# The first nine tiles of a fused gated block, written as straight lists per engine

## The diff under test

Every stage becomes a function of its tile (do_x_scored(i) and so on). Steps 0 to 8 of the pipeline are replaced on each of the four engines by a list of such calls in a new order; steps 9 to 20 keep the loop and its order, and the steps behind them are lists in the old order. Tile 1's cross scores and probabilities lie in b_sh instead of x_sh; tile 0's keys of self-attention are projected into ps_t instead of ps_q. Waits that the new order needs are added (early, and the ones between calls), the scaled gains and biases tg_g and tg_b are made later on VectorE, and the constants are loaded in two parts, with tile 0's context ahead of the cross-attention weights. The number of tiles, the instructions for each and their shapes stay.

```diff
+        def early(eng, product, value, tile):
+
+            if tile < 4:
+                done(eng, product, value)
+
+        def x_buffer(tile):
+
+            return b_sh if tile == 1 else x_sh
+
+        def k_bank(tile):
+
+            return ps_t if tile == 0 else ps_q
+
...
         def landed(eng, sems, tile, each=1):
 
-            eng.wait_ge(sems[tile % INB], 16 * each * (tile // INB + 1))
+            first = 1 if sems is cm_ins and tile % INB == 0 else 0
+            eng.wait_ge(sems[tile % INB], 16 * (each * (tile // INB + 1) - first))
...
             sp.dma_start(x_in[:, 0, :], x_t[0:P]).then_inc(x_ins[0], 16)
-            sp.dma_start(cst[:, :], consts).then_inc(cst_in, 16)
+            sp.dma_start(ident, consts[:, C_ID:C_ID + P]).then_inc(cst_in, 16)
+            sp.dma_start(c_in[:, 0, :], c_t[0:P]).then_inc(cst_in, 16)
             for j, w in enumerate((xwq, xwk, xwv)):
                 sp.dma_start(xw[:, j, :], w).then_inc(xw_in, 16)
-            sp.dma_start(c_in[:, 0, :], c_t[0:P]).then_inc(cm_ins[0], 16)
+            sp.dma_start(cst[:, P:C_END], consts[:, P:C_END]).then_inc(bqk_in, 16)
             for j, v in enumerate((xbq, xbk)):
                 sp.dma_start(bqk[:, j:j + 1], v.rearrange("(d a) -> d a", a=1)).then_inc(bqk_in, 16)
             for h in range(2):
...
+            def do_x_shifted(i):
+
+                done(pool, "x_maxed", i + 1)
+                pool.tensor_tensor(x_buffer(i)[:, :, :], x_buffer(i)[:, :, :], x_mx[:, :].unsqueeze(2).to_broadcast([P, 2 * C, S]),
+                                   ALU.subtract).then_inc(s["x_shifted"], 1)
...
+            def do_xq_masked(i):
+
+                early(pool, "x_scored", i, i)
+                done(pool, "xq_copied", i + 1)
+                pool.tensor_tensor(xq_m[:, :, :, :], xq_T[:, :, :].unsqueeze(2).to_broadcast([P, 2, 2, S]),
+                                   par_mask.unsqueeze(1).unsqueeze(3).to_broadcast([P, 2, 2, S]),
+                                   ALU.mult)
...
+            def do_mask_bias(i):
+
+                early(pool, "x_masked", i - 1, i)
+                landed(pool, cm_ins, i, 3)
+                pool.tensor_scalar(x_bias[:, i % 2, :, :], m_in[:, i % INB, :, :], 0.0, NEVER_X, ALU.is_equal,
+                                   ALU.mult)
...
+            def do_x_normed(i):
+
+                early(pool, "x_turned", i, i)
+                done(pool, "x_rstd", i + 1)
+                pool.tensor_scalar(x_n[:, :], x_in[:, i % INB, :], x_mv[:, 0:1], x_ln[:, 1:2], ALU.subtract,
+                                  ALU.mult).then_inc(s["x_normed"], 1)
...
+            do_x_normed(0)
+            do_mask_bias(0)
+            pool.wait_ge(bqk_in, 48)
+            pool.tensor_tensor(half_mask[:, :], pair_mask[:, 0:C // 2], pair_mask[:, C // 2:C], ALU.add).then_inc(half_made, 1)
+            do_mask_bias(1)
+            do_xq_masked(0)
+            do_xk_masked(0)
+            do_x_normed(1)
+            pool.wait_ge(bias_made, 2)
+            keep_x(0)
+            do_x_shifted(0)
+            do_xq_masked(1)
+            do_xk_masked(1)
+            do_x_normed(2)
+            keep_x(1)
+            do_x_probs(0)
+            do_mask_bias(2)
+            do_x_shifted(1)
+            low(wqkv_lo, wqkv, wqkv_hi, slice(0, 1), wqkv_high, 1, wqkv_low)
+            do_a_normed(0)
+            do_x_normed(3)
+            do_a_low(0)
+            do_x_probs(1)
+            do_xq_masked(2)
+            do_xk_masked(2)
+            low(wqkv_lo, wqkv, wqkv_hi, slice(1, 2), wqkv_high, 2, wqkv_low)
+            do_x_normed(4)
+            done(pool, "x_masked", 3)
+            do_mask_bias(4)
+            low(wqkv_lo, wqkv, wqkv_hi, slice(2, 3), wqkv_high, 3, wqkv_low)
+            do_x_shifted(2)
+            do_a_normed(1)
+            do_mask_bias(3)
+            keep_x(2)
+            do_a_low(1)
+            do_xq_masked(3)
+            do_q_scaled(0)
+            do_x_probs(2)
+            keep_x(3)
+            do_xk_masked(3)
+            do_x_normed(5)
+            keep_x(4)
+            do_b_shifted(0)
+            do_a_normed(2)
+            do_x_shifted(3)
+            do_xq_masked(4)
+            do_a_low(2)
...
+            def do_xq_copied(i):
+
+                if i == 0:
+                    act.wait_ge(bqk_in, 48)
+                early(act, "xk_masked", i, i)
+                done(act, "x_projected", i + 1)
+                act.activation(xq_T[:, :, :].rearrange("p b q -> p (b q)"), ps_x[:, 0:P], ACT.Identity,
...
+            def do_k_squared(i):
+
+                early(act, "q_sumsq", i + 1, i)
+                done(act, "k_projected", i + 1)
+                act.activation(a_sq[:, :, :].rearrange("p h d -> p (h d)"), flat(k_bank(i)), ACT.Square).then_inc(s["k_squared"], 1)
...
+            do_x_rstd(0)
+            do_xn_copied(0)
+            act.wait_ge(xw_turned, 1)
+            act.copy(xwT[:, 0:3, :].rearrange("p a b -> p (a b)"), ps_s[:, 0, 0:3 * P]).then_inc(xw_copied, 1)
+            do_xq_copied(0)
+            do_xk_copied(0)
+            act.wait_ge(xw_turned, 2)
+            act.copy(xwT[:, 3, :], ps_s[:, 1, 0:P]).then_inc(xw_copied, 1)
+            do_x_rstd(1)
+            act.wait_ge(tanh_in, 32)
+            act.activation(tanh_g[:, :], gates_in[:, :], ACT.Tanh).then_inc(tanh_made, 1)
+            act.preload_act_table_set("natural_log_exp_and_others")
+            do_xn_copied(1)
+            do_xq_copied(1)
+            high(wqkv_hi, wqkv, slice(0, 1), wqkv_in[0], wqkv_high)
+            do_xk_copied(1)
+            do_x_exped(0)
+            do_x_rstd(2)
+            high(wqkv_hi, wqkv, slice(1, 2), wqkv_in[1], wqkv_high)
+            do_xn_copied(2)
+            high(w1_hi, w1_whole, quarter(0), w1_in[0], w1_high)
+            do_x_probs_copied(0)
+            do_x_attended(0)
+            do_x_exped(1)
+            do_a_rstd(0)
+            do_x_rstd(3)
+            do_xq_copied(2)
+            do_xk_copied(2)
+            do_a_scaled(0)
+            high(w1_hi, w1_whole, quarter(1), w1_in[1], w1_high)
+            do_xn_copied(3)
+            high(wqkv_hi, wqkv, slice(2, 3), wqkv_in[2], wqkv_high)
+            do_x_rstd(4)
+            do_q_squared(0)
+            do_x_probs_copied(1)
+            high(w1_hi, w1_whole, quarter(2), w1_in[2], w1_high)
+            do_x_attended(1)
+            high(w2_hi, w2_whole, quarter(0), w2_in[0], w2_high)
+            high(w1_hi, w1_whole, quarter(3), w1_in[3], w1_high)
+            do_k_squared(0)
+            do_a_rstd(1)
+            do_q_rnorm(0)
+            do_k_rnorm(0)
+            do_x_exped(2)
+            do_a_scaled(1)
+            do_xq_copied(3)
+            do_q_copied(0)
+            do_xk_copied(3)
+            do_q_squared(1)
+            do_k_copied(0)
+            high(w2_hi, w2_whole, quarter(1), w2_in[1], w2_high)
+            high(w2_hi, w2_whole, quarter(2), w2_in[2], w2_high)
+            do_x_probs_copied(2)
+            do_xn_copied(4)
+            do_q_rnorm(1)
+            do_x_attended(2)
+            do_x_rstd(5)
+            do_a_rstd(2)
+            do_v_copied(0)
...
+            def do_x_masked(i):
+
+                if i == 2:
+                    done(dve, "x_probs_turned", 1)
+                done(dve, "x_scored", i + 1)
+                for j in range(2):
+                    last = dve.tensor_tensor(x_buffer(i)[:, j * C:(j + 1) * C, :].rearrange("p (b c) k -> p b c k", b=2),
+                                             ps_s[:, j, :].rearrange("p (b c k) -> p b c k", b=2, k=S),
+                                             x_bias[:, i % 2, :, :].unsqueeze(2).to_broadcast([P, 2, C // 2, S]), ALU.add)
+                last.then_inc(s["x_masked"], 1)
+
...
+            def do_b_maxed(i):
+
+                b_log = ps_s[:, :, :].rearrange("p a (c k) -> p (a c) k", k=S)
+                if i == 0:
+                    done(dve, "x_probs_turned", 2)
+                done(dve, "b_scored", i + 1)
+                dve.tensor_tensor(b_sh[:, :, :], b_log, causal.unsqueeze(1).to_broadcast([P, 2 * C, S]),
+                                  ALU.add).then_inc(s["b_causal"], 1)
...
+            def do_x_maxed(i):
+
+                early(dve, "x_shifted", i, i)
+                done(dve, "x_masked", i + 1)
+                dve.tensor_reduce(x_mx[:, :], x_buffer(i)[:, :, :], AX_X, ALU.max).then_inc(s["x_maxed"], 1)
+
...
+            def do_k_normed(i):
+
+                done(dve, "k_rnorm", i + 1)
+                dve.tensor_tensor(a_qk[:, 1, :, :], k_bank(i)[:, :, :].rearrange("p a (h d) -> p (a h) d", d=S),
+                                  a_r[:, 1, :].unsqueeze(2).to_broadcast([P, HF, S]), ALU.mult).then_inc(s["k_normed"], 1)
+
...
+            do_x_stats(0)
+            do_x_moments(0)
+            do_x_stats(1)
+            dve.wait_ge(rows_turned, 1)
+            dve.tensor_copy(cols[:, :], ps_y[:, 0:ROWS]).then_inc(cols_made, 1)
+            do_x_moments(1)
+            dve.wait_ge(cols_made, 1)
```

(253 more changed lines are left out.)

966 lines of the change are left out of this document (563 added, 403 removed).

## The computation

```python
def _L0_xattn_ref(query_tokens, key_or_value_tokens, mask, Wq, bq, Wk, bk, Wv, bv, Wo, bo):
    q = proj(query_tokens, Wq, bq)            # 16 heads of 8
    k = proj(key_or_value_tokens, Wk, bk)
    v = proj(key_or_value_tokens, Wv, bv)
    scores = jnp.einsum('bhqd,bhkd->bhqk', q, k) / jnp.sqrt(jnp.float32(dh))
    scores = jnp.where(mask[:, None, :, :] == 0, jnp.float32(-1000000000.0), scores)
    attn = jax.nn.softmax(scores, axis=-1)
    out = jnp.einsum('bhqk,bhkd->bhqd', attn, v)
    ...
def _L0_ffn_ref(x, ln_g, ln_b, Wq, Wk, Wv, q_scale, k_scale, Wo, gate_w, gate_b, w1, b1, w2, b2):
    h = layernorm(x, ln_g, ln_b)
    q, k, v = ...                             # 16 heads of 64
    q = l2norm(q) * q_scale
    k = l2norm(k) * k_scale
    logits = jnp.einsum('bhid,bhjd->bhij', q, k) * QK_SCALE
    logits = jnp.where(causal, logits, NEG_INF)
    attn = jax.nn.softmax(logits, axis=-1)
    out = jnp.einsum('bhij,bhjd->bhid', attn, v)
    out = out.transpose(0, 2, 1, 3).reshape(B, S, H * DH) @ Wo
    h = layernorm(out, ln_g, ln_b)
    gate = jax.nn.softmax(h @ gate_w + gate_b, axis=-1)
    hid = jax.nn.gelu(jnp.einsum('bsd,edf->bsef', h, w1) + b1)
    exp_out = jnp.einsum('bsef,efd->bsed', hid, w2) + b2
    moe = jnp.einsum('bse,bsed->bsd', gate, exp_out)
    return layernorm(moe, ln_g, ln_b)
...
x = x + jnp.tanh(g_xattn[0]) * _L0_xattn_ref(_layernorm(x), ctx_1024, mask, ...)
x = x + jnp.tanh(g_ffn[0]) * _L0_ffn_ref(_layernorm(x), ...)
```

## Baseline

| | before |
|---|---|
| median of three runs | 512.11 us |
| profiled execution, its own time | 511.68 us |
| span of the profile | 509.9 us |
| busy: TensorE (PE) | 454.0 us, 89% |
| busy: VectorE (DVE) | 411.0 us, 81% |
| busy: ScalarE (ACT) | 367.3 us, 72% |
| busy: GpSimd (POOL) | 272.8 us, 53% |
| mean granted TensorE clock | 0.98 of full |

### One profiled run, no edit

The page is one execution under the profiler, slowest core; times in us unless marked ns, Lnnn a source line. Parts: engine busy times, 40 slices in busy tenths (PEclk is TensorE's granted clock), DMA queues, the critical chain, the costliest instruction groups (busy, mean ns, idle before and its releaser), DMA issues.

```text
span 509.9 us, 12541 instructions
## 1 busy us (share of the span) xinstructions
PE 454.0 (89%) x4807; PEld 371.6 (73%) x4807; DVE 411.0 (81%) x711; ACT 367.3 (72%) x658; POOL 272.8 (53%) x273
## 2 busy tenths in 40 slices
PE   3467879999999999999988776899999999999995
PEld 2245657788887888888876665688888888888884
DVE  0727888888899888888888766688889988988996
ACT  2626798888888888788876564666767776776764
POOL 4587798789989999899988654440000000000000
PEclk9868999999999999999999998999999999999999
DMA  4593000000000000000000000050200500230030
GB/s 94 188 304 73 5 17 18 17 3 17 17 19 12 8 17 18 3 3 3 1 3 3 2 3 1 4 164 1 104 3 0 187 0 0 58 127 0 0 82 21
DMA packets 24616, 20.38 MB, mean 40 GB/s; under 512 B 6923, under 2 KB 19014, under 8 KB 24566
## 3 DMA queue, kind: packets, MB, share of 16 engines
q1 hardware_dynamic: 24150, 19.48, 13.0%
q0 software_dynamic: 128, 0.20, 0.3%
q10 hardware_dynamic: 288, 0.00, 0.0%
HBM read 18.56 MB, written 1.11 MB: 39 GB/s over the span
## 4 chain that ended last, share of the span: by engine, by line
PE 53%; POOL 15%; ACT 13%; DVE 13%; issue 3%; SPq 2%; DMA 0%; DVEq 0%; POOLq 0%; ACTq 0%
PE ps_q L984 7%; PE ps_q L986 7%; PE ps_q L985 7%; POOL b_sh L460 5%; PE ps_t L1034 5%; PE ps_y L1120 5%; DVE b_mx L789 4%; DVE b_sh L786 3%; DVE a_ss L781 3%; PE ps_t L984 3%; PE ps_t L986 3%; PE ps_s L984 3%; PE ps_t L985 3%; PE ps_s L986 3%; PE ps_s L985 3%
## 5 line engine op out<-in xcount | busy, mean ns | idle before, releaser
L740 DVE TENSOR_TENSOR hid_lo<-hid,hid_hi 128x512 fp32r<-128x512 f32 x128 | 87.9, 691 | 17.1 <-ACT hid_hi L539 14.8
L512 POOL TENSOR_TENSOR y_v<-y_mv,eps 128x4 f32<-128x4 f32 x3 | 0.6, 201 | 128.0 <-DVE y_mv L908 128.0
L548 ACT ACTIVATE hid<-ps_s,cols 128x512 f32<-128x512 f32 x62 | 42.7, 689 | 23.2 <-PE ps_s L986 23.0
L548 ACT ACTIVATE hid<-ps_t,cols 128x512 f32<-128x512 f32 x62 | 42.6, 688 | 20.2 <-PE ps_t L986 20.2
L984 PE MATMUL ps_q<-hid_hi,w_hi 128*128 128x512 f32 x128 | 50.7, 396 | 0.1
L986 PE MATMUL ps_q<-hid_hi,w_lo 128*128 128x512 f32 x128 | 50.7, 396 | 0.0
L985 PE MATMUL ps_q<-hid_lo,w_hi 128*128 128x512 f32 x128 | 50.5, 395 | 0.0
L460 POOL TENSOR_TENSOR b_sh<-b_sh,b_mx 128x1024 f32<-128x1024 f32 x16 | 30.5, 1906 | 26.3 <-DVE b_mx L789 26.3
L539 ACT CAST hid_hi<-hid 128x512 fp32r<-128x512 f32 x64 | 39.8, 622 | 6.0 <-ACT hid L548 0.7
L1120 PE MATMUL ps_y<-wo_s,b_aT 128*128 128x128 f32 x256 | 33.3, 285 | 6.8 <-ACT b_aT L686 6.1
L1120 PEld LDWEIGHTS ps_y<-wo_s,b_aT 128*128 128x128 f32 x256 | 31.2, 199 | 8.7 <-issue 7.5
(11 more groups left out here) (217 smaller groups left out, 1408.3 us busy)
## 6 DMA issues: line engine op xcount, KB each, us to landing
gate_rows<-gates_dram SPq DMA_DIRECT2D x32, 256.0 KB, 5.0
w_whole<-in_L_ffn_w_dram SPq DMA_DIRECT2D x8, 512.0 KB, 6.8
x_in<-in_x_dram SPq DMA_DIRECT2D x16, 64.0 KB, 2.0
c_in<-in_ctx_dram SPq DMA_DIRECT2D x16, 64.0 KB, 2.0
m_in<-in_mask_BxSxS_if_dram SPq DMA_DIRECT2D x32, 32.0 KB, 2.1
out_dram<-y_all SPq DMA_DIRECT2D x3, 256.0 KB, 2.5
wqkv_whole<-in_L_ffn_Wq_dram SPq DMA_DIRECT2D x1, 512.0 KB, 3.9
wqkv_whole<-in_L_ffn_Wk_dram SPq DMA_DIRECT2D x1, 512.0 KB, 4.5
```

What stands on the lines that cost most here:

```text
L548: act.activation(hid[:, k % RING, :], hid_bank(g, k), ACT.Gelu_apprx_tanh, bias=cols[:, ROW_B1 + k:ROW_B1 + k + 1]).then_inc(hid_done, 1)
L740: dve.tensor_tensor(hid_lo[:, k % RING, :], hid[:, k % RING, :], hid_hi[:, k % RING, :].bitcast(F32), ALU.subtract).then_inc(lo_done, 1)
```

## Forecast, written ahead of the run

The prediction took TensorE to bound the kernel once the pipeline is full. It summed 8 us before tile 0's self-attention scores and 2 us from 50 to 112 us to 10 us off 512.1, thus 502.0 us, range 498 to 507.5.

## Timing with the edit

Run time went up by 0.9%.

The changed kernel takes 516.96 us (median of four runs, 515.51 to 520.04) against 511.9 us for the kernel before: a ratio of 1.009, 95% interval 1.006 to 1.012. It is slower by 0.9%, where 2% faster was forecast. Timed runs of either kernel lie up to 4.5 us apart (the one before from 511.0 to 515.1 us), with different recorded means of TensorE's clock that don't rank the times (of the one before, 0.980 goes with 511.0 to 512.2 us, 0.993 with 513.4 to 513.8, 0.968 with 514.2 to 515.1), so each ratio is taken against runs of the kernel before in the same rounds on the same chip.

The account below looks back on a forecast made before the run.

Parts of the forecast that it names:

- the 8 us ahead of tile 0's self-attention scores: Early chain before tile 0's self-attention scores: 4.2 us from two removed items plus 4 us from overlap.
- TensorE bounds the full pipeline, so what the first tiles lose or gain reaches the end almost whole.: From 112 to 260 us TensorE is busy 144.58 of 148 us; later order is unchanged, so early changes reach the end.
- Only idle time and the slow clock can be saved.: First nine tiles, same instructions in both kernels: up to 112 us TensorE idles 17.6 us, then 7.6 us.
- The way to the other side that the prediction named: Engines stop on late loads or added waits: tiles 3 to 8 start 5 us later, 6 us more out of step.
- Tile 0's self-attention scores, at 56.04 us, come near 48.: On TensorE, tile 0's self-attention scores move from 56.04 to near 48 us by the removed items and overlap.
- The scaled bias and the first rounding remainder, 4.2 us together: Removed from the early chain: scaled bias, 1.87 us of VectorE, and first remainder, 2.31 us of GpSimd.
- The 6.5 us in which TensorE stood up to 25.45 us: TensorE stands from 18.95 us because tile 1's cross scores wait for x_sh; its own buffer gives 4 us of overlap.
- 2 us more of the idle time from 50 to 112 us.: GpSimd busy 52.11 and ACT 52.73 of 62 us, so 2 of TensorE's 7.6 us idle are counted as won.

## Afterwards

### Why the prediction was wrong

**The main cause.** The changed kernel is 0.9% slower because TensorE's clock falls in it where it held before. The new order of the first nine tiles leaves TensorE with less idle time in sum (30.2 us up to the loop, against 32.3) but in longer gaps, and behind them the granted clock falls from 2.4 to 1.2 GHz. Behind a gap of 3.10 us the clock was 0.57 from 49 to 53 us, behind gaps of 2.56 and 0.76 us it was 0.50 from 70.3 to 73.3 us; the same matmuls cost 3.0 us more there than in the kernel before, whose clock held 1.00 from 43 us to the loop. The runs show that this decides between slower and equal: with extra transposes on TensorE alone in these two places the kernel took 514.38 us (ratio 1.0031), and with three smaller gaps filled as well 512.18 us (ratio 0.9991, 0.9971 to 1.0011), where the changed kernel on the same chip took 516.87 (1.0077). The transposes bring no input to any engine sooner by themselves. The clock is the smaller part of the miss, though: the forecast was 10 us of gain, the outcome 5 us of loss, and with the clock held the gain is still about nothing. The larger part is the 8 us ahead of tile 0's self-attention scores that didn't come. The Trainium skill, TensorE: Matmul & The Clock Gate, section "HAM oscillation — how this bites in real kernels", describes a kernel whose waits between groups of matmuls let the clock fall time and again, and names restructuring or more work per group against it. These traces agree in that the clock falls behind waits, and in that more work in them holds it.

**"TensorE bounds the full pipeline, so what the first tiles lose or gain reaches the end almost whole."** Right for the first tiles: the loop began 2.5 us later and the end came 3.8 us later. The other 1.3 us go with a further fall of the clock, at 285 us, in lists that the change left alone.

**"Only idle time and the slow clock can be saved."** This is the step that failed in sign. It took TensorE's busy time for given matmuls as something that could only shrink. It rose by 4.6 us up to the loop, 3.0 in the two falls and 1.6 ahead of 39 us. Of these 1.6, some 1.1 are three groups of instructions that ran at full speed at 18 and 32 us before and at half speed after. Against this the idle time shrank by only 2.1 us. The way to the other side that the prediction named was by waits alone and ended near 513 us; it had none by the clock.

**"Tile 0's self-attention scores, at 56.04 us, come near 48."** This is the step that failed in size: they came at 55.38. The removals themselves happened, but they were worth less than their length. Three readings were off.

- The scaled bias and the first rounding remainder, 4.2 us together, left the chain, yet tile 0's probabilities were turned at 26.43 instead of 27.91 us, 1.5 us sooner. They also need the reciprocal of their sums, ready at 24.18 us before and 24.39 after, and GpSimd had started on them at 25.95: no more than 1.8 us could be won there.
- The 6.5 us in which TensorE stood up to 25.45 us were put down to tile 1's cross scores waiting for the buffer. What ended them was tile 2's turn, which waits for tile 1's masked values on VectorE; it came at 25.10 us in the changed kernel. Tile 1's cross scores did move, from 29.81 to 22.91 us.
- The lead that there was, 4.2 us at tile 0's projected keys (42.72 instead of 46.91), was lost behind them. The remainders of the key and value weights (2.33 and 2.27 us of GpSimd) now ran between 39.8 and 46.1 us, ahead of tile 1's second norm, and TensorE stood 3.10 us before tile 1's turn. Moving the value remainder away did not bring it back (515.97 us): TensorE then waited 1.71 us for VectorE's normed keys, which the keys in the other bank require before tile 0's queries are turned.

So 8 us had been counted from two removed items and an overlap, without the waits that would come last in their place; even with the clock held behind the first gap the scores came at 54.43, 1.6 us sooner than before the change.

**"2 us more of the idle time from 50 to 112 us."** The other way: TensorE idled 9.3 us there (62.00 less 52.74), against 7.6. That GpSimd and ScalarE had 9 to 10 us of slack said nothing of the order in which the waits end.

**The chances.** Slower by 0.9% lies in the class within 1%, which had 0.14; the class of faster by over 1% had 0.82.

**What else was tried.** With tile 0's keys back in their old bank the changed kernel took 523.32 us (1.0189), so that buffer is not the loss. With the new order only up to tile 0's keys, which it projected at 43.74 us, and the old one behind it took 516.11 us (1.0069): that lead is not kept by the old order either. In both the clock fell for longer, so they don't give the order's own worth.

**What stays open.** The medians gave back 4.7 us when the gaps were filled (516.87 to 512.18), the traces less. From tile 0's keys to the loop the changed kernel took 71.39 us, with the gaps filled 69.11, before 64.68: 2.3 of the 6.7 us that the new order had lost there came back with the clock, and 4.4 remain. The two traced executions took 515.39 and 514.28 us. What the other executions won beyond this is not shown. The fall between 284 and 288 us stands in the trace of the changed kernel and in that with all gaps filled, a fall near 296 us in that with two places filled, and neither in the kernel before; why it comes in lists that are the same in all is open. Filling gaps was not tried on the kernel before.

### What to carry to other kernels

When a change reorders work around a matmul engine, add up its busy time for the same instructions as well as its idle time, and look at how long each gap is: a smaller sum in longer pieces can cost more. Before crediting an item that leaves the chain, name the wait that would end last without it: here 4.2 us of removed items were worth 1.5. A cheap test of a clock effect is idle matmuls in the gaps, into a bank that nobody uses then: they can't feed any engine sooner, so what they give back is most likely the clock's. Compare it in the same rounds as the kernel before, whose own median moved from 511.9 to 513.5 us here.

### What the runs showed of the hardware

- The size of a gap alone did not tell whether the clock fell. It fell behind 3.10 us, behind 1.35 and 1.71 us with one transpose between, and behind 1.14, 1.33 and 0.39 us with matmuls between; it held behind 1.22 and 1.38 us in the kernel before, and behind 1.42 and 0.67 us at 282 us there, where the changed kernel with 1.43 and 0.67 us had a fall.
- With two places filled a fall came that had not been there: at 59.7 us, behind the same three gaps behind which the changed kernel had none.
- The granted clock of the profile is not enough by itself at the start. From 20 to 40 us it is 0.63 in the kernel before and 1.00 in the changed one, yet eight transposes of tile 0's probabilities take 1.97 us in both (27.91 and 26.43 us), and eight such take 1.04 to 1.10 us later. The kernel before even ran tile 0's weighted values faster (0.75 us, against 1.10 under a recorded 1.00). The durations decide. The Trainium skill, TensorE: Matmul & The Clock Gate, section "Seeing it yourself", warns that the recorded events of the clock gate have been unreliable; the trace agrees.
